# An LSTM recurrence interleaved with six transformer layers: cell tanh in PSUM, two kinds of small operation on another engine, and new instruction sequences

## The diff under test

The cell's tanh goes to columns 256 to 259 of the PSUM bank that holds the gates, instead of a tile in SBUF; `h_full` reads it there. The clearing of that bank is confined to its first 128 columns. The floor under the squared norms (four times in a slot) and the epsilon of the layer norm (once) move from VectorE to GpSimd, each directly ahead of the power function that uses it. VectorE signals the end of the rotary product, and the sum with the turned half waits for it. The order of calls is new on all four engines, for slots with LSTM steps and for those without. Shown are the new operands, the moved operations and, of the orders, those of GpSimd and TensorE and the head of VectorE's, all for slots with steps.

```diff
 SEED = GROUP // 2
+TCELL_AT = 256
...
-    def __init__(self, sb, sem):
+    def __init__(self, sb, sem, bank):
+        self.bank = bank
         self.whp = sb("whp", [P, PARTS, KT, GATES], BF16)
 
         self.state = sb("state", [P, 5 * HC])
         self.uv = sb("uv", [P, 2 * HC])
-        self.tcell = sb("tcell", [P, HC])
+        self.tcell = bank[:, TCELL_AT:TCELL_AT + HC]
...
     def act_cell(self, nc, act, t):
         act.wait_ge(self.cell_done, t + 1)
-        nc.scalar.activation(self.tcell[:, :], self.state[:, 4 * HC:5 * HC], ACT.Tanh, scale=0.5).then_inc(self.cell_tanh, 1)
+        nc.scalar.activation(self.tcell, self.state[:, 4 * HC:5 * HC], ACT.Tanh, scale=0.5).then_inc(self.cell_tanh, 1)
...
     def dve_full(self, nc, dve, t):
         dve.wait_ge(self.cell_tanh, t + 1)
-        nc.vector.scalar_tensor_tensor(self.word(t, 0), pairs(self.state[:, 0:HC]), 1.0, pairs(self.tcell[:, :]), ALU.add, ALU.mult).then_inc(self.h_full, 1)
+        nc.vector.scalar_tensor_tensor(self.word(t, 0), pairs(self.state[:, 0:HC]), 1.0, pairs(self.tcell), ALU.add, ALU.mult).then_inc(self.h_full, 1)
...
-        lstm = Lstm(sb, sem)
+        lstm = Lstm(sb, sem, ctx.enter_context(nc.psum_tensor("gates", [P, 512], F32)))
...
-        gates = pb("gates")
+        gates = lstm.bank
...
+        mul_done = Count(sem("mul_done"), 4)
...
                 @present
                 def norm(y, c):
+                    sum_done.wait(pool, y, c + 1)
+                    hs = slice(8 * (c // 2), 8 * (c // 2) + 8)
+                    ss_in.inc(nc.gpsimd.tensor_scalar(ss[:, y.b, c, :], ss[:, y.b, c, :], NORM_FLOOR, None, ALU.max))
                     ss_in.wait(pool, y, c + 1)
-                    hs = slice(8 * (c // 2), 8 * (c // 2) + 8)
                     norm_in.inc(nc.gpsimd.tensor_tensor(qn[:, y.b, hs] if c % 2 == 0 else kn[:, hs], ss[:, y.b, c, :], power[:, 0:8], ALU.pow))
 
...
                 def rstd(x):
+                    aggr_done.wait(pool, x, 1)
+                    var_in.inc(nc.gpsimd.tensor_scalar(mv[:, 1:2], mv[:, 1:2], LN_EPS, None, ALU.add))
                     var_in.wait(pool, x, 1)
                     rstd_in.inc(nc.gpsimd.tensor_tensor(rsd[:, :], mv[:, 1:2], power[:, 0:1], ALU.pow))
...
                     turn(y, 0, 0)
                     turn(y, 0, 1)
                     turn(y, 1, 0)
+                    seeds(0, 4)
+                    edge_a(x)
+                    norm(y, 0)
                     turn(y, 1, 1)
                     turn(y, 2, 0)
-                    edge_a(x)
-                    norm(y, 0)
+                    norm(y, 1)
                     turn(y, 2, 1)
-                    norm(y, 1)
                     edge_b(x)
-                    v_copy(y, 4)
                     rstd(x)
+                    edge_b_keep(x)
+                    norm(y, 2)
                     turn(y, 3, 0)
                     turn(y, 3, 1)
+                    norm(y, 3)
+                    v_copy(y, 4)
+                    seeds(4, SLOTS)
                     v_copy(y, 5)
-                    norm(y, 2)
-                    norm(y, 3)
-                    seeds(0, 4)
-                    seeds(4, SLOTS)
-                    edge_b_keep(x)
                 else:
                     rot_table(x)
                     turn(y, 0, 0)
...
 
                 if steps.n:
                     scores(x, 0)
+                    recur()
                     qkv(y, 0, 1)
-                    recur()
                     qkv(y, 0, 0)
                     qkv(y, 1, 1)
                     qkv(y, 1, 0)
                     recur()
+                    turn_p(x, 0)
                     qkv(y, 2, 1)
                     qkv(y, 2, 0)
-                    turn_p(x, 0)
                     scores(x, 1)
                     recur()
                     turn_p(x, 1)
                     qkv(y, 3, 1)
                     qkv(y, 3, 0)
-                    qkv(y, 4, 1)
+                    values(x, 0)
                     recur()
-                    values(x, 0)
                     turn_qk(y, 0)
                     turn_p(x, 2)
                     wo_first(x, 0)
+                    wo_first(x, 1)
                     recur()
                     turn_p(x, 3)
-                    wo_first(x, 1)
+                    qkv(y, 4, 1)
                     values(x, 1)
                     recur()
                     wo_last(x, 0)
...
                     w1_val(x, 1)
                     w1_val(x, 2)
                     w1_val(x, 3)
+                    recur()
                     turn_qk(y, 2)
-                    recur()
                     w2_first(x, 0)
                     w2_first(x, 1)
+                    recur()
+                    turn_qk(y, 3)
                     w2_last(x, 0)
-                    recur()
                     w2_last(x, 1)
-                    turn_qk(y, 3)
...
-            nc.vector.memset(gates[:, :], 0.0).then_inc(bank_clear, 1)
+            nc.vector.memset(gates[:, 0:GM * QUAD], 0.0).then_inc(bank_clear, 1)
...
-                    nc.vector.tensor_tensor(heads(qk[:, c, :]), heads(raw[:, c, :]), tab.broadcast_to([P, 8, DHEAD]), ALU.mult)
+                    mul_done.inc(nc.vector.tensor_tensor(heads(qk[:, c, :]), heads(raw[:, c, :]), tab.broadcast_to([P, 8, DHEAD]), ALU.mult))
...
                 @present
-                def rot_floor(y, c):
-                    sum_done.wait(dve, y, c + 1)
-                    ss_in.inc(nc.vector.tensor_scalar(ss[:, y.b, c, :], ss[:, y.b, c, :], NORM_FLOOR, None, ALU.max))
-
-                @present
                 def fin_add(y, c):
+                    mul_done.wait(dve, y, c + 1)
...
-                @present
-                def var(x):
-                    aggr_done.wait(dve, x, 1)
-                    var_in.inc(nc.vector.tensor_scalar(mv[:, 1:2], mv[:, 1:2], LN_EPS, None, ALU.add))
 
...
                 if steps.n:
                     row_max(x, 0)
                     row_bias(x, 0)
+                    gate_turn()
+                    gate_sum()
+                    uv()
+                    cell()
                     row_max(x, 1)
+                    h_full()
+                    h_rest()
+                    row_inv(x, 0)
+                    h_third()
+                    row_bias(x, 1)
+                    row_scale(x, 0)
+                    rot_mul(y, 0)
+                    gate_turn()
+                    gate_sum()
+                    rot_sum(y, 0)
+                    uv()
+                    cell()
+                    row_inv(x, 1)
+                    row_scale(x, 1)
+                    h_full()
+                    h_rest()
+                    h_third()
+                    fin_add(y, 0)
+                    row_max(x, 2)
+                    gate_turn()
+                    gate_sum()
+                    row_bias(x, 2)
+                    row_max(x, 3)
+                    uv()
+                    cell()
+                    rot_mul(y, 1)
+                    h_full()
+                    row_bias(x, 3)
...
```

More of the change, by code:

```diff
@@ L273, in lstm_stage @@
         whp = lstm.whp
-        ps = [ctx.enter_context(nc.psum_tensor(f"gates{i}", [P, 512], F32)) for i in range(2)]
+        ps = [ctx.enter_context(nc.psum_tensor(f"sums{i}", [P, 512], F32)) for i in range(2)]
         pj = [ctx.enter_context(nc.psum_tensor(f"proj{i}", [P, 512], F32)) for i in range(2)]
@@ L873, in slot @@
                     edge_a(x)
-                    edge_b(x)
                     norm(y, 0)
                     norm(y, 1)
+                    edge_b(x)
                     turn(y, 2, 0)
@@ L880, in slot @@
                     turn(y, 3, 0)
+                    turn(y, 3, 1)
                     norm(y, 2)
                     norm(y, 3)
-                    turn(y, 3, 1)
                     v_copy(y, 4)
@@ L1120, in slot @@
                     qkv(y, 1, 0)
-                    qkv(y, 2, 1)
-                    qkv(y, 2, 0)
                     turn_p(x, 0)
@@ L1125, in slot @@
                     turn_p(x, 1)
-                    turn_qk(y, 0)
+                    qkv(y, 2, 1)
+                    qkv(y, 2, 0)
                     qkv(y, 3, 1)
@@ L1130, in slot @@
                     turn_p(x, 2)
+                    turn_qk(y, 0)
                     turn_p(x, 3)
@@ L1139, in slot @@
                     qkv(y, 4, 1)
+                    qkv(y, 4, 0)
                     turn_qk(y, 2)
-                    qkv(y, 4, 0)
                     turn_back(x)
@@ L1278, in slot @@
                     exp(x, 0, 1)
+                    gate_tanh()
                     exp(x, 0, 2)
-                    gate_tanh()
-                    square(y, 0)
                     cell_tanh()
                     exp(x, 0, 3)
+                    square(y, 0)
                     raw_copy(y, 0)
@@ L1293, in slot @@
                     square(y, 1)
+                    raw_copy(y, 1)
                     take_p(x, 0)
-                    square(y, 2)
```

(110 more changed lines are left out.)

## The program it belongs to

```python
def step(carry, xw_t):                      # 1,024 steps, one after the other
    a = xw_t + prev_h @ Wh
    i, f, o = sigmoid(a[:, :H]), sigmoid(a[:, H:2*H]), sigmoid(a[:, 2*H:3*H])
    g = tanh(a[:, 3*H:])
    next_c = f * prev_c + i * g
    next_h = o * tanh(next_c)
...
for i in range(DEPTH):                      # 6
    x = attn_layer(shift_tokens(x), Wqkv[i], q_scale[i], k_scale[i], Wo[i]) + x
    x = ffn_layer(shift_tokens(x), ln_g[i], ln_b[i], W1[i], b1[i], W2[i], b2[i]) + x
return x0 + x
# attn_layer: q, k are l2-normalised, k = k / max(norm(k), 1e-12); rotary; softmax over 128 keys
# ffn_layer: layer norm with (var + 1e-5), then a * gelu(gate) @ W2
```

## The kernel as it stood

| what | value |
| --- | --- |
| median of three runs | 4330.57 us |
| profiled execution, its own time | 4325.76 us |
| its span in the trace | 4324.0 us |
| busy: TensorE, VectorE, ScalarE, GpSimd | 4118.2, 3380.0, 2807.2, 1587.3 us |
| granted TensorE clock, mean | 0.954 |
| cell tanh on ScalarE, 1,032 times | mean 205 ns |
| power function on GpSimd, 384 times | mean 1661 and 1674 ns |

### Its profile

The page is one execution under the profiler, slowest core; times in us unless marked ns, Lnnn a source line. Parts: engine busy times, 40 slices in busy tenths (PEclk is TensorE's granted clock), DMA queues, the critical chain, the costliest instruction groups (busy, mean ns, idle before and its releaser), DMA issues. The chain is left out here.

```text
span 4324.0 us, 141978 instructions
## 1 busy us (share of the span) xinstructions
PE 4118.2 (95%) x55996; PEld 2931.4 (68%) x55996; DVE 3380.0 (78%) x11907; ACT 2807.2 (65%) x8600; POOL 1587.3 (37%) x2159
## 2 busy tenths in 40 slices
PE   8997999999999999999999999999999999999997
PEld 6775666766667666676666666666666666666666
DVE  4445888888888888888888888888888888886664
ACT  3333667676676766767667666676666766767775
POOL 0002333433434333343333443343334434344443
PEclk6556999999999999999999999999999999999999
DMA  5001334334333433433433333343343333334341
GB/s 183 32 22 50 104 95 129 100 98 123 117 93 111 123 104 95 132 106 89 129 116 93 113 119 101 95 139 99 95 128 105 98 116 118 99 98 144 117 133 52
DMA packets 313608, 455.35 MB, mean 105 GB/s; under 512 B 213488, under 2 KB 241392, under 8 KB 299632
## 3 DMA queue, kind: packets, MB, share of 16 engines
q1 hardware_dynamic: 312944, 446.26, 34.0%
HBM read 380.01 MB, written 66.19 MB: 103 GB/s over the span
## 5 line engine op out<-in xcount | busy, mean ns | idle before, releaser
L917 PE MATMUL mm<-wqkv,xa 128*128 128x512 f32 x2304 | 1122.1, 609 | 0.0
L788 POOL TENSOR_TENSOR turned<-raw,rotl 128x256 f32<-128x256 f32 x768 | 587.1, 779 | 1127.3 <-issue 728.2
L175 PE MATMUL gates<-whp,hist 128*6 128x256 bf16 x21504 | 743.2, 273 | 75.7 <-DVE hist L217 70.6
L175 PEld LDWEIGHTS gates<-whp,hist 128*6 128x6 bf16 x21504 | 439.0, 85 | 420.2 <-DVE hist L217 313.7
L1230 ACT ACTIVATE pr<-st,nb,qn 128x128 f32<-128x128 f32 x1536 | 685.8, 461 | 51.8 <-DVE nb L1489 42.2
L917 PEld LDWEIGHTS mm<-wqkv,xa 128*128 128x128 f32 x2304 | 391.7, 190 | 352.9 <-issue 346.5
L190 DVE STREAM_TRANSPOSE turns<-gates 128x256 f32<-128x256 f32 x896 | 401.2, 448 | 124.5 <-PE gates L175 101.3
L182 ACT ACTIVATE state<-gsum 128x16 f32<-128x16 f32 x896 | 193.7, 216 | 464.5 <-DVE gsum L194 459.6
L186 ACT ACTIVATE tcell<-state 128x4 f32<-128x4 f32 x1032 | 211.8, 205 | 334.3 <-DVE state L204 334.1
L803 POOL COPY va<-vb 64x512 f32<-64x512 f32 x192 | 116.0, 608 | 797.2 <-ACT vb L1179 797.2
L796 POOL TENSOR_TENSOR qn<-ss,power 128x8 f32<-128x8 f32 x192 | 321.4, 1674 | 173.9 <-DVE ss L1460 165.6
(11 more groups left out here) (107 smaller groups left out, 8372.6 us busy)
## 6 DMA issues: line engine op xcount, KB each, us to landing
wqkv<-in_Wqkv SPq DMA_DIRECT2D x288, 512.0 KB, 4.4
w<-in_W SPq DMA_DIRECT2D x48, 1408.0 KB, 6.4
wo<-in_Wo SPq DMA_DIRECT2D x48, 1024.0 KB, 4.9
w<-in_W SPq DMA_DIRECT2D x48, 768.0 KB, 4.6
kT<-k_windows SPq DMA_DIRECT2D x96, 256.0 KB, 5.7
va<-v_windows SPq DMA_DIRECT2D x96, 256.0 KB, 5.7
k_windows<-kT SPq DMA_DIRECT2D x96, 256.0 KB, 4.2
v_windows<-vb SPq DMA_DIRECT2D x96, 256.0 KB, 4.5
```

The costliest lines, as they stand in the source:

```text
L175: last = nc.tensor.matmul(g[j * QUAD:j * QUAD + PARTS * BATCH, 0:GM * QUAD].rearrange("p (m c) -> p m c", c=QUAD), self.parts(t - 1, k), w ...
L788: ins = nc.gpsimd.tensor_tensor(dst[:, :, a, :], src[:, :, 1 - a, :], tab[:, :, a, :].broadcast_to([P, 8, HALF]), ALU.mult)
L917: ins = nc.tensor.matmul(mm[c % 2][:, :], shifted(xa, y.b, k), wqkv[:, c, k, :], start=(k == 1), stop=(k == 0))
```

## Forecast, written ahead of the run

TensorE was taken as the nearest bound in the long stage, busy 485.95 of 500 us, with only its gaps to win. 28 us there and 5 us in the last stage gave 4330 - 33, near 4298 us, range 4240 to 4350.

## Timing with the edit

The kernel now needs 2.2% less time.

The changed kernel takes 4235.67 us, the median of four runs (4235.20 to 4236.17), against 4330.27 us before. The ratio is 0.9778, with a 95% interval of 0.9766 to 0.9789: 95 us less. The profiled execution took 4235.78 us, with a span of 4234.0 us.

What follows compares the result with a forecast made beforehand.

Steps and rivals of the forecast that it cites:

- 28 us for the interleaved stage: Stretch from 500 to 3900 us: somewhat under half of TensorE's 68 us of idle waits taken as won, 28 us.
- 15 ns a step: `h_full` with one operand in PSUM may lose its stretching, 179 against 165 ns, or pay as much for reading there.
- the rest: The order of calls, named as what remains of the change's effect on the step chain, without a size of its own.
- The ceiling: Stage with LSTM steps: TensorE's work stays, so at most its gaps can be won, 68 us of idle TensorE.
- The moved operations: Four floors a slot, nearly 1 us of about 35 us of VectorE work; they delay only steps they stand before.
- The ends: First stage, 378 us of bare chain, stays within 3 us; last stage, TensorE idle 50 of 424 us, gives 5 us.
- The rival, four projections between two steps and a longer wait elsewhere: One more step in each of 84 slots waits 0.41 us, adding 34 us, near 4365 us; chance of slower 0.25.

## Looking back

### Why the prediction fell short

The prediction was a time of 4298 us, 33 us less than before, in a range from 4240 to 4350 us. The direction was right; the measured 4235.67 us is 95 us less and below the range.

**The main cause.** The new orders of calls, on all four engines together, make the whole gain: with the tanh back in SBUF and the floors and epsilon back on VectorE, they took 4230.89 us against 4326.13 before. Most of what there was to win lay in collisions between VectorE and GpSimd, in which a small VectorE operation of an LSTM step lasts until a GpSimd instruction ends. In the kernel before, untouched but for GpSimd's rotary product (the turned half of a query or key row times its table) cut to one head of eight, the time was 4244.60 us against 4324.26. Of these 80 us, 72.7 lie in the interleaved stage, the slots with LSTM steps, which the whole change made 80.7 us shorter. Before, 80 cells and 84 `h_third` (the third of the three words of the hidden state) ended with a rotary product and were stretched; after the change no cell and one `h_third`. In the changed kernel the same cut gains nothing that can be told (ratio 0.9781 against 0.9778). The product is not shorter in the changed kernel (median 728 ns before, 732 after); it runs at other times, and more often it is GpSimd that waits. 291 of 768 products last over 0.85 us, against 192 before; each of these starts while a VectorE operation with two inputs runs and ends about 0.59 us after that operation ends. The mean rose. Before:

```profile
L788 POOL TENSOR_TENSOR turned<-raw,rotl 128x256 f32<-128x256 f32 x768 | 587.1, 779 | 1127.3 <-issue 728.2 <-ACT raw L1179 308.5 <-DVE qk L1465 90.6
```

After:

```profile
L791 POOL TENSOR_TENSOR turned<-raw,rotl 128x256 f32<-128x256 f32 x768 | 672.6, 888 | 1118.4 <-issue 572.3 <-ACT raw L1186 546.2
```

GpSimd's products lost 85 us of time, 779 to 888 ns each, on an engine that is busy 45% of the stretch from 2000 to 2500 us. VectorE's four small operations of a step (the cell, `h_full`, `h_rest`, `h_third`) won 88 ns, 751 to 663, or 91 us over 1,032 steps. These are not 91 us of time won one for one: with the tanh back in SBUF, 31 us of collisions stood at `h_full`, and the kernel took no longer.

**The step that failed: 28 us for the interleaved stage, with the collisions sized at 15 ns a step.** This stage gave 80.7 us. The prediction read the stretching from `h_full` alone, 179 ns against 165, and took 15 ns a step as what PSUM might save; the orders of calls, which make the gain, were left as "the rest" without a size. The large collisions were the cell's operation, 212 ns, and `h_third`, 198, which stand beside `h_full` among VectorE's groups and take 164 and 165 ns after. Added up, the four stood at 751 ns against 655 in the bare steps of the first stage: 96 ns a step, not 15.

**The ceiling was too low, and less than half of it was taken.** The prediction let at most TensorE's idle waits for the hidden state be won, 68 us from 500 to 3900 us, and took 28 of them without a reason for the share. These waits went almost wholly, from 70.6 to 0.6 us over the run. All idle time of TensorE in the interleaved stage fell from 99.4 to 35.2 us, 64 us. The other 16.5 us came out of TensorE's busy time there, 3375.7 to 3359.2 us for the same work: busy time in the profile covers gaps, and a ceiling from idle time alone leaves them out. The weight loads waited 313.7 us for the hidden state before and 165.8 after. TensorE's groups over the run, idle time behind the second bar, before:

```profile
L175 PE MATMUL gates<-whp,hist 128*6 128x256 bf16 x21504 | 743.2, 273 | 75.7 <-DVE hist L217 70.6
L175 PEld LDWEIGHTS gates<-whp,hist 128*6 128x6 bf16 x21504 | 439.0, 85 | 420.2 <-DVE hist L217 313.7
```

After:

```profile
L177 PE MATMUL gates<-whp,hist 128*6 128x256 bf16 x21504 | 742.5, 273 | 20.9 <-DVE hist L219 0.6
...
L177 PEld LDWEIGHTS gates<-whp,hist 128*6 128x6 bf16 x21504 | 438.7, 85 | 255.1 <-DVE hist L219 165.8
```

**The moved operations were counted as a help and were none.** Taking nearly 1 us of floors a slot from VectorE was put on the side of gains. With the old orders, the tanh in PSUM and the moves together cost 36 us (4362.17 against 4326.13): the four small operations rose from 751 to 777 ns, and VectorE waited 49 us from 500 to 3780 us for the power function of the layer norm, where no such wait was listed before. With the new orders they make no difference that can be told (0.9778 whole, 0.9781 without them). Tanh and moves were not tried apart.

**The ends were nearly right.** The first stage was to stay within 3 us and is 3.9 us shorter: its last matmul starts at 373.6 us instead of 377.4, and at 377.8 with the tanh back in SBUF and the floors back on VectorE; 28 ns of tanh at 136 bare steps are 3.8 us. The last stage was to give 5 us and gave 5.4.

**The rival, four projections between two steps and a longer wait elsewhere, was real but not for the whole.** TensorE's new order, put alone among the old orders of the other engines with the product short, took 4452.32 us against 4244.60, and TensorE waited 96.2 us for the hidden state from 500 to 3780 us, against 0.7. With the other three new orders these waits are 0.6 us. The orders are one design and cannot be judged by one engine.

**What stays open** is how the last 15 us divide, and how much of the new orders' gain is collisions avoided and how much collisions and other work placed where TensorE covers them. Over the steps that start from 1500 to 2500 us, the time from the start of a step's transposition to the end of its third word is 2.579 us in the mean before, 2.483 with the product short in the old orders, but 2.548 after the change. The cell and `h_third` wait less there, other parts of the step longer, and TensorE hardly waits all the same. So the new orders remove nearly all of the two large collisions, and also place what is left where it does less harm; how much is which was not measured.

### What to carry to other kernels

Where a chain of small VectorE operations decides when the next matmul starts, compare the mean of each with its median or with its least time before counting idle time: a collision with GpSimd shows as a longer operation and not as a wait. Then ask which GpSimd instruction ended with the long ones, and whether a matmul waited for them: shorten that one instruction as a test, and move it to another time before moving work to GpSimd. Change the orders of all engines as one; one engine's order taken from a better set can cost more than the set gains.

### What the runs showed of the hardware

A small VectorE operation with two SBUF inputs that meets GpSimd's rotary product ends when the product ends: the cell's operation of 0.16 us took 0.65 and ended at 2015.03 us, the products at 2015.01, and so did 80 cells and 84 `h_third` before, 17 to 24 ns after a product's end. The Trainium skill, SBUF — State Buffer, section "SBUF: two separate sides", says that a VectorE operation with two SBUF inputs and a GpSimd operation that reads SBUF hold a shared pair of ports exclusively and for the whole instruction, whichever starts first. The traces agree for the product in both directions: the cell's mean fell to 164 ns, and the product rose to 888 where it started behind a VectorE operation of two inputs. They agree as well where one input lies in PSUM: `h_full` never took over 164 ns in the changed kernel, against a most of 673 ns before; with the tanh in PSUM and the old orders, 83 of them began while the product ran and took 161 ns at most.

They do not agree for GpSimd's power function over 128x8 elements, which has two SBUF inputs and lasts 1.6 us. Before, 161 `h_full`, 161 `h_rest` and 161 `h_third` ran wholly inside such an instruction, and none took over 167 ns. Those of one step, GpSimd first:

```profile
2021.62 1.65 POOL L796 TENSOR_TENSOR qn<-ss,power 128x8 f32<-128x8 f32 x1
...
2022.31 0.17 DVE L213 TENSOR_TENSOR hist<-hist 128x4 f32<-128x4 f32 x1
2022.50 0.17 DVE L217 TENSOR_TENSOR hist<-hist 128x4 f32<-128x4 f32 x1
```

So a long GpSimd instruction beside a step is not a collision by itself; why this one does not hold VectorE up stays open.

The cell's tanh took a median of 177 ns into PSUM against 205 into SBUF. The Trainium skill, ScalarE: Activation LUTs, section "Step-by-step: what each stage is for", says that ScalarE reaches PSUM faster than SBUF; the trace agrees, by 28 ns. `h_full` did not pay for reading there: in the first stage, with GpSimd idle, it took 160 ns against 164.

The same maximum over 128x8 elements takes 167 ns on VectorE in the new orders, 239 on VectorE in the old ones, and 243 on GpSimd.
